# Layer 2's self half: h turned by TensorE, or stored to DRAM and turned by VectorE

### What is the reference?

```python
# --- layer 2 ---
h = jnp.maximum(_layernorm(x, axis=-1), 0.0)
adj_norm = adj / (jnp.sum(adj, axis=-1, keepdims=True) + EPS)
h_neigh = jnp.einsum('bnm,bmf->bnf', adj_norm, h)
h_concat = jnp.concatenate([h, h_neigh], axis=-1)
x = x + relu(jnp.einsum('bnk,ko->bno', h_concat, weight) + bias)
```

### What was edited?

The clamped rows aren't scaled any more. SyncE stores layer 2's unclamped `y` to a DRAM tensor, in four stores of 256 KB per graph. It loads them back as four more units of the adjacency's ring, VectorE turns them with its 32x32 transpose, and the split clamps them. TensorE's transposes (`ht`) and GpSimd's step `hs` are gone. The neighbour product is scaled in PSUM first, and the self product is added onto it by a step of its own (`ws`). The storage of `fixed` is no longer shared with `hs`. The lists of steps are new.

```diff
-        hs = sb("hs", [P, 2, D])
-        fixed = hs[:, :, 0:P]
+        fixed = sb("fixed", [P, 2, P])
...
-        RING_USES = 12
+        RING_USES = 8
...
-                        sp.wait_ge(turn_ok, upto(g, 2 * NT, n - 1))
-                    block = adj_d[g, c * HALF:(c + 1) * HALF, m * P:(m + 1) * P].rearrange("(f j) (q i) -> q j f i", j=32, i=32)
+                        sp.wait_ge(turn_ok, upto(g, UNITS, n - 1))
+                    if n < 2 * NT:
+                        rows = adj_d[g, c * HALF:(c + 1) * HALF, m * P:(m + 1) * P]
+                    else:
+                        c, d = divmod(n - 2 * NT, ND)
+                        for pair in (2 * c, 2 * c + 1):
+                            sp.wait_ge(h_out[pair], 16 * (g + 1))
+                        rows = h_rows[c * HALF:(c + 1) * HALF, d * P:(d + 1) * P]
+                    block = rows.rearrange("(f j) (q i) -> q j f i", j=32, i=32)
...
+                elif kind == "h_store":
+                    pair = step[1]
+                    if g > 0:
+                        sp.wait_ge(turn_ok, upto(g - 1, UNITS, UNITS))
+                    sp.wait_ge(y_ok, upto(g, 3 * NT, NT + 2 * pair + 2))
+                    sp.dma_start(h_rows[pair * CH:(pair + 1) * CH, :].rearrange("(t p) d -> p t d", p=P),
+                                 y[:, 2 * pair % TH:2 * pair % TH + 2, :]).then_inc(h_out[pair], 16)
...
-                elif kind == "hs":
...
-                    for t in (2 * pair, 2 * pair + 1):
-                        nc.gpsimd.tensor_scalar(hs[:, t % 2, :], y[:, t % TH, :], 0.0, deg[:, 1, t:t + 1],
-                                                ALU.max, ALU.mult).then_inc(hs_ok, 1)
...
-                    nc.scalar.activation(ht_hi[:, d, :], bank(RING[d]), ACT.Copy).then_inc(ht_hi_ok, 1)
+                    nc.scalar.activation(ht_hi[:, d, :], turned[:, n % 2, :], ACT.Relu).then_inc(ht_hi_ok, 1)
...
                     if L == 2 and half == 1:
-                        dve.wait_ge(hs_ok, upto(g, NT, t - TH + 1))
+                        dve.wait_ge(h_out[(t - TH) // 2], 16 * (g + 1))
                     if L == 3 and half == 0:
-                        dve.wait_ge(hs_ok, upto(g, NT, TH + t + 1))
+                        dve.wait_ge(h_out[(TH + t) // 2], 16 * (g + 1))
...
-                    nc.vector.tensor_tensor(ht_lo[:, d, :], bank(RING[d]), f(ht_hi[:, d, :]), ALU.subtract).then_inc(ring_free, 1)
+                    n = 2 * NT + ND * c + d
+                    dve.wait_ge(ht_hi_ok, upto(g, 2 * ND, ND * c + d + 1))
+                    nc.vector.scalar_tensor_tensor(out=ht_lo[:, d, :], in0=turned[:, n % 2, :], scalar=0.0, in1=f(ht_hi[:, d, :]),
+                                                   op0=ALU.max, op1=ALU.subtract).then_inc(adj_ok, 1)
...
-                elif kind == "ht":
...
-                    for d in range(ND):
-                        if not second:
-                            ring_wait(ring_use(g, ring_of["ht", 2, c] + d))
-                        for q in range(2):
-                            at = slice((2 * second + q) * P, (2 * second + q + 1) * P)
-                            last = nc.tensor.transpose(bank(RING[d])[:, at], hs[:, q, d * P:(d + 1) * P], ident[:, :])
-                    last.then_inc(ht_mm, 1)
...
-                                three(o, ht_hi[:, d, at], ht_lo[:, d, at], wb_hi[:, d, :], wb_lo[:, d, :], d == 0, False)
-                                last = three(o, pt_hi[:, d, at], pt_lo[:, d, at], wb_hi[:, ND + d, :], wb_lo[:, ND + d, :], False, d == ND - 1)
+                                last = three(o, pt_hi[:, d, at], pt_lo[:, d, at], wb_hi[:, ND + d, :], wb_lo[:, ND + d, :],
+                                             q == 0 and d == 0, False, skip=True)
...
+                elif kind == "ws":
+
+                    _, c, p = step
+                    if p == 0:
+                        pe.wait_ge(adj_ok, upto(g, UNITS, 2 * NT + ND * (c + 1)))
+                    pe.wait_ge(scaled_p_ok, upto(g, TH, 2 * c + p + 1))
+                    for q in range(2):
+                        o = bank(RING[p])[:, q * D:(q + 1) * D]
+                        at = slice((2 * p + q) * P, (2 * p + q + 1) * P)
+                        for d in range(ND):
+                            last = three(o, ht_hi[:, d, at], ht_lo[:, d, at], wb_hi[:, d, :], wb_lo[:, d, :], False, d == ND - 1, skip=True)
+                    last.then_inc(ws_mm, 1)
```

More of the change, by code:

```diff
@@ L49, in gnn_stack @@
     F0, F1 = SPACES[0][0], SPACES[1][0]
+    h_rows = nc.dram_tensor("h_rows", (N, D), f32, kind="Internal").ap()
+    UNITS = 2 * NT + 2 * ND
     ctx = ExitStack()
@@ L173, in gnn_stack @@
         y_ok, h_hi_ok, h_ok = sem("y_ok"), sem("h_hi_ok"), sem("h_ok")
-        hs_ok = sem("hs_ok")
+        scaled_p_ok, ws_mm, h_out = sem("scaled_p_ok"), sem("ws_mm"), [sem(f"h_out{p}") for p in range(NT // 2)]
         agg_mm = sem("agg_mm")
@@ L235, in gnn_stack @@
+                store.0@0 ld.16@-1 plain.0@-2 ld.17@-1 h_store.2@-1 h_store.3@-1 plain.1@-2 ld.18@-1 ld.19@-1 plain.2@-2
+                ld.0@-2 plain.3@-2 store.1@0 plain.4@-2 ld.1@-2 ld.2@-2 plain.5@-2 ld.3@-2 load_first@-2 load_x.0@-2 ld.4@-2
+                store.2@0 ld.5@-2 ld.6@-2 ld.7@-2 plain.6@-2 ld.8@-2 plain.7@-2 ld.9@-2 store.3@0 plain.8@-2 ld.10@-2
+                load_x.1@-2 plain.9@-2 ld.11@-2 plain.10@-2 ld.12@-2 ld.13@-2
             """,
             "pool": """
-                sum.1.3@0 xb.2@-1 xb.3@-1 rms.1@0 xb.4@-1 xb.5@-1 rstd.2.0@-1 xb.6@-1 hs.0@-1 xb.7@-1 hs.1@-1 sum.2.0@0
@@ L238, in gnn_stack @@
[L238 to L241, removed]
+                rstd.1.0@-2 rms.0@-1 xb.0@-2 tail.6@-1 tail.7@-1 sum.1.0@-1 xb.1@-2 sum.1.1@-1 xb.2@-2 rstd.1.1@-2 sum.1.2@-1
@@ L242, in gnn_stack @@
+                sum.1.3@-1 rms.1@-1 xb.3@-2 rstd.2.0@-2 sum.2.0@-1 sum.2.1@-1 sum.2.2@-1 sum.2.3@-1 fsum.0@-2 xb.4@-2 rms.2@-1
+                xb.5@-2 xb.6@-2 xb.7@-2 rstd.2.1@-2 fsum.1@-2 sum.3.0@-1 fsum.2@-2 sum.3.1@-1 fsum.3@-2 rstd.3.0@-2 sum.3.2@-1
+                sum.3.3@-1 tail.0@-2 rms.3@-1 tail.1@-2 tail.2@-2 fsum.4@-2 fsum.5@-2 rstd.3.1@-2 tail.3@-2 fsum.6@-2
+                tail.4@-2 tail.5@-2 sum.0.0@-2 fsum.7@-2 sum.0.1@-2 sum.0.2@-2 sum.0.3@-2
             """,
             "act": """
-                pt_hi.3.0.1@0 act_hi.3.1@1 adj_hi.4@-1 fix_hi.6@0 silu.3.2@1 act_hi.3.2@1 sq.0.0@0 hid.0.0@0 sq.0.1@0
@@ L261, in gnn_stack @@
+                rowsum.13@-2 hid.2.1@-1 sq.2.1@-1 sq.2.2@-1 rowsum.14@-2 silu.1.2@-1 silu.1.3@-1 h_hi.2.0@-2 act_hi.1.2@-1
+                sq.2.3@-1 h_hi.2.1@-2 pt_hi.1.1.0@-2 act_hi.1.3@-1 h_hi.2.2@-2 pt_hi.1.1.1@-2 h_hi.2.3@-2 hid.2.2@-1
+                hid.2.3@-1 ht_hi.0.0@-2 rowsum.15@-2 silu.2.0@-1
             """,
             "dve": """
-                wadd.1.1.0@0 h_lo.2.0@0 norm.2.3@0 bn.2.4@0 h_lo.2.1@0 wadd.1.1.1@0 act_lo.1.0@1 aggr.2.4@0 result.0@1
-                h_lo.2.2@0 bn.2.6@0 h_lo.2.3@0 aggr.2.6@0 norm.2.4@0 norm.2.5@0 act_lo.1.1@1 norm.2.6@0 h_lo.2.4@0 turn.0@-1
@@ L265, in gnn_stack @@
[L265 to L283, removed]
+                wadd.2.1.1@0 bn.3.4@0 scale.3.0@1 turn.1@-1 bn.3.6@0 aggr.3.4@0 aggr.3.6@0 adj_lo.0@-1 h_lo.3.2@0 scale.3.1@1
@@ new lines, in gnn_stack @@
+                h_lo.3.3@0 norm.3.4@0 norm.3.5@0 scale.3.2@1 norm.3.6@0 h_lo.3.4@0 norm.3.7@0 turn.2@-1 h_lo.3.5@0 h_lo.3.6@0
+                fix_lo.4@0 act_lo.3.0@1 adj_lo.1@-1 h_lo.3.7@0 bn.1.0@-1 adj_lo.2@-1 turn.3@-1 result.2@1 turn.4@-1 ac_hi.0@0
+                ac_lo.0@0 adj_lo.3@-1 act_lo.3.1@1 scale.3.3@1 fix_lo.5@0 adj_lo.4@-1 turn.5@-1 act_lo.3.2@1 fix_lo.6@0
+                turn.6@-1 fix_lo.7@0 adj_lo.5@-1 act_lo.3.3@1 turn.7@-1 ac_hi.1@0 ac_lo.1@0 bn.1.2@-1 adj_lo.6@-1 aggr.1.0@-1
@@ new lines, in gnn_stack @@
+                aggr.1.2@-1 result.3@1 turn.8@-1 msq.0@0 norm.1.0@-1 rms_rows.0@0 norm.1.1@-1 scale.0.0@0 scale.0.1@0
+                scale.0.2@0 scale.0.3@0 h_lo.1.0@-1 norm.1.2@-1 act_lo.0.0@0 adj_lo.7@-1 turn.9@-1 act_lo.0.1@0 bn.1.4@-1
+                h_lo.1.1@-1 norm.1.3@-1 aggr.1.4@-1 bn.1.6@-1 aggr.1.6@-1 adj_lo.8@-1 h_lo.1.2@-1 turn.10@-1 act_lo.0.2@0
+                norm.1.4@-1 adj_lo.9@-1 norm.1.5@-1 h_lo.1.3@-1 turn.11@-1 adj_lo.10@-1 h_lo.1.4@-1 turn.12@-1 norm.1.6@-1
+                norm.1.7@-1 adj_lo.11@-1 h_lo.1.5@-1 act_lo.0.3@0 turn.13@-1 ac_hi.2@0 msq.1@0 h_lo.1.6@-1 h_lo.1.7@-1
@@ new lines, in gnn_stack @@
+                adj_lo.12@-1 rms_rows.1@0 adj_lo.13@-1 turn.14@-1 pt_lo.1.0.0@-1 pt_lo.1.0.1@-1 ac_lo.2@0 turn.15@-1
+                scale.1.0@0 wadd.1.0.0@-1 scale.1.1@0 scale.1.2@0 adj_lo.14@-1 scale.1.3@0 act_lo.1.0@0 bn.2.0@-1 result.0@0
+                wadd.1.0.1@-1 act_lo.1.1@0 aggr.2.0@-1 adj_lo.15@-1 bn.2.2@-1 aggr.2.2@-1 norm.2.0@-1 norm.2.1@-1 norm.2.2@-1
+                norm.2.3@-1 h_lo.2.0@-1 pt_lo.1.1.0@-1 act_lo.1.2@0 h_lo.2.1@-1 h_lo.2.2@-1 pt_lo.1.1.1@-1 act_lo.1.3@0
```

(69 more changed lines are left out.)

331 lines of the change are left out of this document (139 added, 192 removed).

### Where does the old version spend its time?

One profiled execution on the slowest core, in us unless ns is written; L12 is line 12 of the kernel. 1 busy time (PEld: TensorE's weight loads), 2 busy tenths in 40 slices (PEclk: granted clock), 3 DMA queues, 4 the chain that ended last, 5 costly groups with the idle time before them and its releaser, 6 DMA issues.

```text
span 2307.3 us, 43017 instructions
## 1 busy us (share of the span) xinstructions
PE 2236.8 (97%) x14084; PEld 2001.9 (87%) x14084; DVE 1708.2 (74%) x3673; ACT 1358.1 (59%) x3122; POOL 1055.6 (46%) x1369
## 2 busy tenths in 40 slices
...
DMA packets 622243, 181.76 MB, mean 79 GB/s; under 512 B 548607, under 2 KB 587495, under 8 KB 622023
## 3 DMA queue, kind: packets, MB, share of 16 engines
...
q10 hardware_dynamic: 672, 0.05, 0.0%
...
## 4 chain that ended last, share of the span: by engine, by line
PE 87%; DVE 4%; issue 2%; DMA 2%; POOL 2%; SPq 1%; ACT 1%; ACTq 0%; DVEq 0%; POOLq 0%
PE ps L1103 28%; PE ps L1104 27%; PE ps L1105 27%; PE ps L1215 1%; DVE y L1004 1%; PE ps L1274 1%; PE ps L1266 1%; SPq L554 1%; POOL sq_sum L691 1%; DVE h_lo L1010 1%; PE ps L1171 1%; DVE blocks L957 1%; DMA v_b<-in_L_gnn_b 1%; DVE sq_sum L1074 0%; PE ps L1160 0%
## 5 line engine op out<-in xcount | busy, mean ns | idle before, releaser
L1103 PE MATMUL ps<-adj_hi,h_hi 128*128 128x512 f32 x1536 | 619.1, 403 | 32.3 <-DVE h_lo L1010 30.7
L1105 PE MATMUL ps<-adj_hi,h_lo 128*128 128x512 f32 x1536 | 607.1, 395 | 0.0
L1104 PE MATMUL ps<-adj_lo,h_hi 128*128 128x512 f32 x1536 | 607.0, 395 | 0.0
L691 POOL TENSOR_TENSOR sq_sum<-sq_sum,sq 128x256 f32<-128x256 f32 x384 | 323.6, 843 | 255.5 <-ACT sq L824 239.7
L1103 PEld LDWEIGHTS ps<-adj_hi,h_hi 128*128 128x128 f32 x1536 | 289.8, 189 | 85.7 <-DVE h_lo L1010 36.3
L1105 PEld LDWEIGHTS ps<-adj_hi,h_lo 128*128 128x128 f32 x1536 | 289.0, 188 | 70.4
L1104 PEld LDWEIGHTS ps<-adj_lo,h_hi 128*128 128x128 f32 x1536 | 289.8, 189 | 47.0
L824 ACT ACTIVATE sq<-ps,b_col 128x256 f32<-128x256 f32 x512 | 214.3, 471 | 154.6 <-PE ps L1105 57.3
L1103 PE MATMUL ps<-ac_hi,w_hi 128*128 128x256 f32 x1024 | 289.8, 283 | 4.8 <-DVE ac_lo L1063 4.2
L1103 PE MATMUL ps<-w_hi,act_hi 128*128 128x256 f32 x1024 | 291.3, 285 | 1.6 <-DVE tail L1094 1.6
L1105 PE MATMUL ps<-w_hi,act_lo 128*128 128x256 f32 x1024 | 288.9, 282 | 0.0
...
## 6 DMA issues: line engine op xcount, KB each, us to landing
plain<-in_adj SPq DMA_DIRECT2D x256, 256.0 KB, 2.7
blocks<-in_adj SPq DMA_DIRECT2D x1024, 64.0 KB, 2.3
...
```

Source lines behind the costliest of these rows:

```text
L691: nc.gpsimd.tensor_tensor(sq_sum[:, :], sq_sum[:, :], sq[:, q, :], ALU.add).then_inc(sum_ok, 1)
L1103: nc.tensor.matmul(o, w_hi, m_hi, start=start, stop=False, skip_group_check=skip)
L1104: nc.tensor.matmul(o, w_hi, m_lo, start=False, stop=False, skip_group_check=skip)
L1105: return nc.tensor.matmul(o, w_lo, m_hi, start=False, stop=stop, skip_group_check=skip)
```

### How fast was the old version?

| what | value |
|---|---|
| median time of 3 runs | 2307.09 us (2306.78 to 2307.28) |
| the profiled execution, its own time | 2309.39 us |
| its span | 2307.3 us |
| TensorE busy | 2236.8 us (97%) |
| VectorE busy | 1708.2 us (74%) |
| ScalarE busy | 1358.1 us (59%) |
| GpSimd busy | 1055.6 us (46%) |
| TensorE's share of the chain that ended last | 87% |
| granted TensorE clock, share of full | 0.995 |

### What was predicted before the run?

The prediction took TensorE to bound the kernel: 2307.1 us, less 27.5 us of removed transposes, plus 3 us of waits, gave 2282.6 us. It predicted 2282 us, between 2273 and 2297 us.

### What happened to the run time?

New time over old: 1.0368, so slower.

| what | before | after |
|---|---|---|
| median time | 2306.94 us (2306.74 to 2307.28, 4 runs) | 2393.49 us (2384.61 to 2394.51, 4 runs) |
| ratio to before, 95% interval | | 1.0368 [1.0347, 1.0390] |
| span of the profiled execution | 2307.3 us | 2392.7 us |
| TensorE busy | 2236.8 us (97%) | 2256.0 us (94%) |
| TensorE's share of the chain that ended last | 87% | 45% |

First the busy time by stretch, which answers the earlier trace rows. Columns: length; TensorE, its weight loads, VectorE, ScalarE, GpSimd; clock, DMA share, GB/s.

The account below looks back on a forecast made before the run.

Parts of the forecast that it names:

- TensorE bounds the kernel, and what it no longer does comes off the end: In the long stretches TensorE idles about 1%; work taken from it there shortens the kernel nearly in full.
- Four steps of four transposes a graph, 0.43 us each, are 27.5 us: On TensorE, removing these transpose steps in 16 graphs saves 64 x 0.43 = 27.5 us.
- The 0.07 us behind them: On TensorE, the switch after a transpose step costs some 0.07 us more, from gaps of 0.20 and 0.13 us.
- 45 us more of VectorE's transposes, four more loads and the stores cost nothing at the end: Beside TensorE: VectorE goes from 76% to 78% busy, DMA engines at 0.34 get four more units and stores.
- 3 us for waits of the first graph and of the new order: Allowance of 3 us for TensorE's waits on the round trip in the first graph and in the new order.
- The first graph hides nothing: In the first graph no earlier layer 3 fills TensorE during the DRAM round trip; covered by the 3 us allowance.
- The way to the other side that was named: Added units or stores make TensorE wait 2.5 us a graph, 40 us, about 2320 us; slower by over 0.2%: chance 0.08.

Follow-up runs that it names:

- the mended order: New operations of the change in the lists of the kernel before, set in by hand, with four more steps moved in the middle graphs: 2294.09 us, ratio 0.9938.

### Why was the prediction wrong?

The main cause of the slowdown is the new lists of steps that came with the change, not its operations. With the same operations in the lists of the kernel before, and the new steps set into them by hand, the kernel took 2317.91 us; with four more steps moved it took 2294.09 us, 0.9938 [0.9924, 0.9951] of before. The changed kernel took 2393.49 us, and what it runs differs from these two in the lists alone. So 99 us lie in the order.

- **TensorE bounds the kernel, and what it no longer does comes off the end.** Right for the operations, and only where the order is good. TensorE had 1% of idle time before, so that there was little slack for a step that comes late.
- **Four steps of four transposes a graph, 0.43 us each, are 27.5 us.** Too large. A middle graph went from 136.4 to 134.6 us in the mended order, 1.8 us where 1.72 were forecast, but that agreement is in part luck: 0.7 us of it is a shorter wait for the low part of the next graph's h, which the kernel before has too (11.2 us in twelve graphs, 2.4 us in the mended order). About 1.1 us a graph, 17 us in all by this estimate, are the operations'. The transposes themselves cost what was read, 0.36 us at the step in the lines and 0.37 us in the mean of all 64. The 0.07 us behind them were read at one step and taken for all four, and the starts of a graph's wide and 256-column matmuls, 130.8 us in sum before, are 131.2 us in the mended order; by what wasn't tried.
- **45 us more of VectorE's transposes, four more loads and the stores cost nothing at the end.** Right as far as the runs show. The transposes measured 43.6 us, and the mended order ran with all of these at 134.6 us a graph. Cutting the added loads from 64 KB to 2 KB in the changed kernel left it at 2399.5 us.
- **3 us for waits of the first graph and of the new order.** This step failed. It took the new lists for a detail and didn't compare where they put a wait and what stands behind it on the same engine. They cost 76 us against the old lists as first filled in, and 99 us against the mended ones:
  - The load of the next graph's x is issued 7.7 us ahead of its first use instead of 17 us. VectorE's first layer-norm statistics (`bn.1.0`) stand earlier in their new list, GpSimd reads the old x three steps later in its own, and SyncE comes late itself: it waits 1.5 us a graph for GpSimd's step where it waited 6.4 us. How the 9.4 us divide between these wasn't tried.
  - VectorE waits for that load 3.1 us a graph, 45.4 us in all against 4.9 us, with the step that empties the bank of layer 3's down projection (`result.2`) three steps behind it in its list. TensorE waits for that step 14 times, 42.1 us in all.
  - After ten of these fourteen pauses TensorE's clock is at half. Over the whole execution it is at 1.2 GHz for 73.6 us instead of 24.8 us, 24 us of work. With the statistics moved behind `result.2`, the wait went, the time at half clock fell to 32.3 us, and the kernel to 2358.35 us.
  - That gave 35 us and not the 66 us that the long wait and its clock amount to, as VectorE's wait moved to the next load in SyncE's list: 39.3 us for the adjacency's blocks instead of 11.4 us. TensorE then waits 12.5 and 7.9 us for VectorE's steps behind it (`ac_lo` and `hid`), 0.5 and 1.4 us before the move.
- **The first graph hides nothing.** Right in direction, too small: in the mended order the first two graphs take 9 us more than before.
- **The way to the other side that was named**, the ring or the stores holding up the next graph by 2.5 us each, 2320 us in all, was not what happened. VectorE waited 3.5 us in the whole execution for the reloaded h, and the pause came in layer 3, whose operations the change doesn't touch. The range of 2273 to 2297 us held the time of the same operations in a good order (2294.09 us, with some 9 us of it from the shorter wait for h) and not the kernel that was to be forecast.

Open remains how the 64 us between the run with one step moved (2358.35 us) and the mended old lists (2294.09 us) divide among the single places, and whether the first graphs can be had back.
